# The squares of A laid out in DRAM by pairs of tiles, in a graph network layer on one core

### Which function is being tuned?

```python
# x, adj: (64, 128, 128) float32; 64 graphs of 128 nodes
h = jnp.maximum(_layernorm(x, axis=-1), 0.0)
# _L0_gnn_ref(r=h, e=adj, A=adj, ...), NG = 64 offsets, NF = 128 filters
diff = e[:, :, :, None] - offsets
g = jnp.exp(coeff * diff * diff)
h = ssp(jnp.einsum('bijg,fg->bijf', g, W1) + b1)      # ssp(x) = softplus(x) - ln 2
Wf = jnp.einsum('bijf,gf->bijg', h, W2) + b2
rf = jnp.einsum('bjd,fd->bjf', r, Wa)
Wf = Wf * A[:, :, :, None]
y = jnp.einsum('bjf,bijf->bif', rf, Wf * A[:, :, :, None])   # so A enters squared
y = ssp(jnp.einsum('bif,df->bid', y, Wd1) + bd1)
y = jnp.einsum('bid,ed->bie', y, Wd2) + bd2
x = x + y
```

### Which lines change?

How the squares lie in DRAM.

The DRAM tensor `squares` gets the order graph, pair, u, tile in the pair, 512 elements, in place of graph, quarter, u, four tiles, 512 elements. The load of a pair then reads one contiguous run of 8 KB (2,048 float32) for each partition; before, it read two runs of 4 KB, 8 KB apart from start to start. The tile in the on-chip memory keeps its order, so the store is split into eight transfers, each of 16 partitions (8 KB in all), whose rows go to two places in DRAM, 4 KB in each. The counts that wait for the store go from 16 to 128 per graph.

```diff
-    squares = nc.dram_tensor("squares", (B, QUARTERS, 2, QT, HALF), fp32, kind="Internal").ap()
+    squares = nc.dram_tensor("squares", (B, PAIRS, 2, 2, HALF), fp32, kind="Internal").ap()
...
+        STORES = 16 * 2 * QUARTERS
...
             def store_squares(b):
                 sp.wait_ge(adj_squared, b + 1)
-                flat = squares[b, :, :, :, :].rearrange("k u t (r e) -> (k u t r) e", e=N)
-                sp.dma_start(flat, adj_sq[:, :]).then_inc(squares_stored, 16)
+
+                for k in range(QUARTERS):
+                    for u in range(2):
+                        rows = adj_sq[(2 * k + u) * 16:(2 * k + u + 1) * 16, :]
+                        to = squares[b, 2 * k:2 * k + 2, u, :, :].rearrange("p t (r e) -> p (t r) e", e=N)
+                        sp.dma_start(to, rows).then_inc(squares_stored, 16)
 
             def load_squares(b, p):
-                t = 2 * (p % 2)
                 sp.dma_start(sq_wide[:, p % RING, :, :, :],
-                             squares[b, p // 2, :, t:t + 2, :].partition_broadcast(P)).then_inc(sq_in[p % RING], 16)
+                             squares[b, p, :, :, :].partition_broadcast(P)).then_inc(sq_in[p % RING], 16)
...
                         if ahead == PAIRS:
-                            sp.wait_ge(squares_stored, 16 * (b + 2))
+                            sp.wait_ge(squares_stored, STORES * (b + 2))
...
-            sp.wait_ge(squares_stored, 16)
+            sp.wait_ge(squares_stored, STORES)
...
-                        square_adj(b + 1, 16 * (b + 1))
+                        square_adj(b + 1, STORES * (b + 1))
```

### Where does the old version spend its time?

The page is one execution under the profiler, slowest core; times in us unless marked ns, Lnnn a source line. Parts: engine busy times, 40 slices in busy tenths (PEclk is TensorE's granted clock), DMA queues, the critical chain, the costliest instruction groups (busy, mean ns, idle before and its releaser), DMA issues.

```text
span 3323.0 us, 56605 instructions
## 1 busy us (share of the span) xinstructions
PE 3113.7 (94%) x12743; PEld 1748.2 (53%) x12743; DVE 2983.0 (90%) x4816; ACT 2962.9 (89%) x2179; POOL 2511.2 (76%) x1284
## 2 busy tenths in 40 slices
PE   8999999999999999999999999998999999999998
PEld 4555555554555555555555555554545555555544
DVE  6999999998889999999999999898888888899888
ACT  8999989898888989999999999898888888889886
POOL 6887877777777778778777777777777777777776
PEclk9999999999999999999999999999999999999999
DMA  9999999999999999999999999999999999999996
GB/s 262 262 266 259 257 258 257 251 243 235 239 241 250 255 260 261 257 256 260 260 257 252 246 251 256 250 245 236 237 242 243 243 241 243 244 245 245 242 241 161
DMA packets 258203, 822.87 MB, mean 248 GB/s; under 512 B 28688, under 2 KB 61456, under 8 KB 258192
## 3 DMA queue, kind: packets, MB, share of 16 engines
q1 hardware_dynamic: 258192, 822.76, 103.5%
HBM read 814.25 MB, written 8.39 MB: 248 GB/s over the span
## 4 chain that ended last, share of the span: by engine, by line
DMA 68%; POOL 13%; issue 12%; POOLq 3%; PE 2%; SPq 1%; DVE 1%; ACT 0%; DVEq 0%; ACTq 0%
DMA sq_wide<-squares 57%; POOL factor L280 13%; DMA squares<-adj_sq 11%; POOLq L269 3%; PE filt_ps L574 1%; SPq L187 1%; POOL x_bd L257 1%; PE z_ps L569 0%; DVE product L388 0%; POOLq L279 0%; SPq L197 0%; DVE y_now L396 0%; POOLq L257 0%; ACT soft L501 0%; POOL rstd L259 0%
## 5 line engine op out<-in xcount | busy, mean ns | idle before, releaser
L280 POOL TENSOR_TENSOR factor<-sq_wide,rft 128x1024 f32<-128x1024 f32 x1024 | 2400.7, 2369 | 566.1 <-DMA sq_wide<-squares 522.6
L574 PE MATMUL filt_ps<-h,weights_sb 64*128 64x512 f32 x8192 | 2574.3, 609 | 80.8 <-ACT h L510 68.3
L388 DVE SCALAR_TENSOR_TENSOR product<-filt_ps,b_col,factor 128x512 f32<-128x512 f32 x2048 | 1517.8, 744 | 297.4 <-POOL factor L280 214.7
L574 PEld LDWEIGHTS filt_ps<-h,weights_sb 64*128 64x128 f32 x8192 | 1232.2, 186 | 901.4 <-issue 486.8
L569 PE MATMUL z_ps<-gauss,weights_sb 64*128 64x512 f32 x4096 | 1414.7, 616 | 100.7 <-ACT soft L501 84.6
L396 DVE TENSOR_REDUCE y_now<-product 128x4 f32<-128x512 f32 x2048 | 1381.9, 678 | 0.0
L501 ACT ACTIVATE soft<-z_ps,weights_sb 128x2048 f32<-128x2048 f32 x512 | 1001.5, 1956 | 72.6 <-PE z_ps L569 68.5
L510 ACT ACTIVATE h<-soft 128x2048 f32<-128x2048 f32 x512 | 971.8, 1898 | 0.2
L569 PEld LDWEIGHTS z_ps<-gauss,weights_sb 64*128 64x128 f32 x4096 | 553.6, 188 | 543.4 <-issue 354.8
L490 ACT ACTIVATE sq<-dist_wide,weights_sb 128x1024 f32<-128x1024 f32 x512 | 586.1, 1145 | 158.7 <-DMA dist_wide<-distances 150.3
L495 ACT ACTIVATE gauss<-sq 128x1024 f32<-128x1024 f32 x512 | 534.3, 1044 | 0.1
(11 more groups left out here) (41 smaller groups left out, 293.2 us busy)
## 6 DMA issues: line engine op xcount, KB each, us to landing
sq_wide<-squares SPq DMA_DIRECT2D x512, 1024.0 KB, 20.3
dist_wide<-distances SPq DMA_DIRECT2D x1024, 256.0 KB, 16.2
x_sb<-x_t SPq DMA_DIRECT2D x64, 64.0 KB, 12.8
adj_sb<-distances SPq DMA_DIRECT2D x64, 64.0 KB, 19.2
squares<-adj_sq SPq DMA_DIRECT2D x64, 64.0 KB, 18.4
out_t<-out_sb SPq DMA_DIRECT2D x64, 64.0 KB, 20.6
weights_sb<-weights SPq DMA_DIRECT2D x1, 545.5 KB, 6.4
```

What stands on the lines that cost most here:

```text
L280: nc.gpsimd.tensor_tensor(factor[:, n % R_RING, :, :].rearrange("p u (c j) -> p u c j", c=GROUPS), sq_wide[:, p % RING, :, n % 2, :].rearr ...
L388: nc.vector.scalar_tensor_tensor(out=product[:, c, :], in0=filt_ps[:, c, :], scalar=b2_col[:, 0:1], in1=factor[:, n % R_RING, c % 2, :], o ...
L574: return nc.tensor.matmul(filt_ps[:, c, :], w2_sb[rows, :], h[rows, buf, c, :], start=first, stop=not first)
```

### How fast was the old version?

| | |
|---|---|
| time, median of 3 runs | 3310.23 us (3275.36 to 3351.26) |
| the profiled execution's own time | 3324.85 us |
| its span | 3323.0 us |
| TensorE (PE) busy | 3113.7 us (94%) |
| VectorE (DVE) busy | 2983.0 us (90%) |
| ScalarE (ACT) busy | 2962.9 us (89%) |
| GpSimd (POOL) busy | 2511.2 us (76%) |
| moved by DMA | 822.87 MB, 248 GB/s over the span |
| chain that ended last: loads of squares | 57% of the span |
| chain: GpSimd, the multiply into factor | 13% |
| chain: store of squares | 11% |

### Faster or slower?

Change in run time: -3.4%.

The kernel after took 3187.16 us (median of 4 executions, 3180.3 to 3193.43) beside 3310.78 us before (median of 4, 3275.36 to 3351.26). The ratio is 0.966, 95% interval 0.958 to 0.974: faster by 3.4%, about 124 us. The executions also lie closer together: 13 us from lowest to highest, 76 us before. The profiled execution took 3193.43 us with a span of 3191.6 us.

A forecast was written before the change was run, and what follows sets the result against it. The prediction took the transfers to bound the kernel, with TensorE close behind. From 3,310 us it took 30 us for fewer packets and added 40 us for the eight stores: 3,320 us, no change, range 3,210 to 3,430.

The forecast's parts named there:

- the 272 ns of a packet: Squares loads: a 4 KB packet takes about 272 ns, which looks like waiting for the memory's bytes, unchanged by the change.
- the direction that had been given 0.25: Whole kernel: faster by over 2%, chance 0.25, against 0.42 for within 2% and 0.33 for slower.
- What bounds the kernel here is the transfers: Whole kernel: DMA engines occupied for 103.5% of 16 engines' span, with TensorE close behind, busy 3,113.7 us.
- The waits of 411.1 and 122.5 us: Between 400 and 2,900 us: GpSimd waits 411.1 us for sq_wide, ScalarE 122.5 us for dist_wide.
- The term for fewer packets: Squares loads: 65,536 packets of 8 KB replace 131,072 of 4 KB, counted as 30 us saved.
- the case for faster: Squares loads: fixed share of 26 ns per packet saved whole, 106 us, giving 3,205 us; faster by over 2% had 0.25.
- The term for the eight stores: Store of each graph: eight issues in place of one, plus uneven sharing, mostly covered by loads in flight; 40 us lost.
- the 4 us more that were counted: Store of each graph: SyncE's extra issue time for eight stores in place of one, some 4 us per graph.
- Slower through two engines that carry all rows of the store: Small stores spread over only two engines delay every load: 93 us more, 3,405 us; slower had chance 0.33.
- The 1.5 us per graph on two engines: Small stores: two engines carry 64 rows of 512 B per graph instead of 8, 56 x 26 ns more.

### Why was the prediction wrong?

Forecast were 3,320 us (3,210 to 3,430) and no change; measured were 3187.16 us, faster by 3.4%. Two steps failed: the 272 ns of a packet were taken for a price of its bytes, so that nothing but fewer packets could win time, and the eight stores were entered as a loss of 40 us, where they are what won it. The gain was the direction that had been given 0.25, but by 106 us saved on packets, which is not how it came.

- **"What bounds the kernel here is the transfers": right, but read wrongly.** The waits of 411.1 and 122.5 us were real, and they are what went (to 64.5 and 1.9 us). But the share of 103.5% was taken to mean that the transfer engines were at their limit. The same mixture of loads without computation ran at 318 GB/s, at a share of 103.0%; the kernel before moved 248 GB/s with its engines as fully occupied. The kernel after, from 500 to 1,000 us, kept its full pace at a share of 101%. Packet time counts how long packets are under way, and they were under way longer than they need be.
- **"272 ns for 4 KB ... looks like waiting for the memory's bytes, which stay the same": this step failed.** With the same 4 KB packets, and one wait per graph added to the kernel before, their mean time fell from 270 to 228 ns by the packet records, and the kernel took 3173.8 us. So the 272 ns were in part the state of the queues, and no fixed price of the bytes.
- **The term for fewer packets, 30 us (106 us in the case for faster): right that it is small.** With the 8 KB runs and a single store the kernel took 3295.3 us (3252 to 3302 us), a ratio of 0.997 with an interval of 0.960 to 1.035. In isolated loads beside those of distances, 8 KB runs gave 316 GB/s and 4 KB runs 318.
- **The term for the eight stores, 40 us lost: wrong in sign, and the term that decided.** With the store split and nothing else changed, the median was 3183.7 us, ratio 0.970 (0.954 to 0.986). The issues do take SyncE long, and longer than the 4 us more that were counted: 6.48 us for the eight in this line of the timeline of after (start, duration, line), against 0.45 us for the one before:

```profile
1525.23 6.48 SPq L198 DMA_DIRECT2D squares<-adj_sq  x8
```

- **Slower through two engines that carry all rows of the store, 3,405 us: its step happened, and cost nothing that shows.** The step was that each small store goes through two transfer engines alone. The packets of under 512 B, the completions, number 28,688 both before and after, though the kernel after has 448 transfers more: its 512 stores complete with two each (512 x 2 = 64 x 16). Where the split store went to the old layout, whose rows lie one behind the other, there were 35,856, which is 448 x 16 more. The Trainium skill, DMA: Bandwidth & Descriptors, section "Why a DMA increments its semaphore by 16 and not by 1", has the number of engines divide the outer sizes of both sides, and these counts agree. The 1.5 us per graph on two engines left no mark: with two completions for each store the kernel took 3187.2 us, with 16 (in the old layout) 3183.7 us.

The main cause of the measured gain: in the kernel before, the queues of the 16 transfer engines never ran empty and the engines ran out of step, the last finishing a load of squares 10.9 us (median) after the first, and 20.3 us after its issue, where the four buffers allow some 18.4 us (three pairs of 6.1 us, an estimate). Each load counts only when the last engine is done, and in that state the engines delivered 248 GB/s, less than the 260 GB/s or so that the computation asks for, so GpSimd and ScalarE waited. In the kernel after the spread is 1.4 us and a load lands after 10.1 us, and from the 22nd graph on the queues run empty once per graph and move over 300 GB/s between. What shows it is the kernel before with a single wait per graph added, in which SyncE lets everything issued land before it goes on: 3173.8 us, ratio 0.955 (0.948 to 0.962), with no part of the change. With that wait in the first graph only, the engines drifted apart again and the kernel took 3330.7 us, ratio 1.000 (0.994 to 1.007). Of the change it is the split of the store that does it, not the 8 KB runs for which the layout was made: alone, the split store was fast in three executions of four, and the 8 KB runs with one store in none.

What stays open: by what property the eight small stores do this. Seven small stores ahead of the one large one, with which SyncE issues for 3.9 us per graph, were slow in three executions of four (3354 to 3402 us; the fourth took 3175.4 us); but the split store takes it 4.4 us in the old layout and 6.5 us in the kernel after, so the time on issuing is not excluded. The split store alone was slow in one of four (3352.9 us). Nor are empty queues always needed: in the first twenty graphs of the kernel after they never ran empty, and a graph took 49.4 to 50.0 us against mostly 49.1 later, with engines 5 to 6 us apart and loads that landed after 17 to 18 us. It was also not shown why loads take longer when the engines are far apart, nor that the spread is the cause and not another mark of the same state. The wait that was added empties the queues, brings the engines into step and lets the store land after 1.6 us in place of 18.4 us, all at once; in the kernel before, SyncE's wait for the store sends the first load of a graph off some 4 us late, and no run removes that delay by itself. With transfers alone, and loads that land after 19.0 us, the rate was 318 GB/s, so long queues by themselves are not it; within that run it fell from some 330 to 280 GB/s where the spread grew from 2.5 to nearly 5 us.

### What carries over to other kernels?

A DMA share at or above 100% does not say that the transfers are at their limit, nor that they hold up the kernel: measure what the same mixture of loads delivers alone, compare the time a load takes to land with what its ring of buffers allows, and look at how far apart the engines finish one load. Where a deep ring of loads keeps the queues from ever running empty, try one place per iteration at which the issuing engine waits for everything in flight, before working on the size or layout of the loads; here that one wait was worth 4.5%, and the whole change of layout and store 3.4%. When a change touches both a load and a store, measure each alone, as the part that was meant to pay may be the one that does nothing.

### What did the hardware show that was not expected?

- The same loads go at two paces: 239 to 264 GB/s in every 5 us of the 200 us shown of the kernel before, or mostly 305 to 337 GB/s, with pauses, in the kernel after. In one execution the kernel with seven spare stores crossed from one to the other on its own: from 56.1 us per graph (graphs 32 to 37, engines 11.2 us apart) to 49.1 us (graphs 56 to 61, 2.7 us apart).
- One issue of a small store took SyncE 0.31 us (median) where the store completes with 16 packets, and 0.62 us where it completes with two; for the eight of a graph, with what stands between them, that is 4.4 and 6.5 us.
- Loads over half the partitions are dear. Alone, 1 MB over 128 partitions in runs of 4 KB went at 406 GB/s, 2.58 us for each; with two loads of 256 KB over 64 partitions beside it the set took 1.573 MB / 318 GB/s = 4.95 us. The added 0.524 MB cost 2.36 us, 222 GB/s. The other two forms of the large load, worked out alike, give 210 GB/s each. The Trainium skill, SBUF — State Buffer, section "Door 1: The DMA port swizzle (why `[64,N]` ≈ `[32,N]`)", says that 64 partitions reach 8 of the 16 ports and gives some 218 GB/s as their limit; the 210 to 222 GB/s worked out here lie about it.
- The advice in the Trainium skill, Perfetto Trace Analysis, section "DMA Optimizations", is that going from 2 KB to 4 or 8 KB can raise throughput much. No run here has pieces of 2 KB; from 4 to 8 KB the gain was 4% for such loads alone, and none in this kernel's mixture.
- A gap of 64 B in the on-chip buffer of the squares, with transfers that made nobody wait, went with a granted TensorE clock of 0.976 and 3337.9 us. Why was not found.
